# Four-layer cross-attention stack on one Trainium2 core: products that nothing reads in TensorE's waits of the last layer, and the join of two half sums moved ahead of three packings in layer 2

## The chip, the cores and the metric

One Trainium2 chip, one core. The metric is the time of the whole program on the device in microseconds (us). TensorE (PE, with its weight loads PEld), VectorE (DVE), ScalarE (ACT), GpSimd (POOL) and SyncE (SP) run their own streams of instructions and wait for each other on semaphores. SP issues nearly all loads.

## The reference

64 tokens of width 256 pass through four layers, each a cross attention over 6272 context rows, a self attention and a feed-forward, every one behind a layer norm and added to x:

```python
for l in range(4):
    x = x + xattn_l(_layernorm(x), ctx_2048)
    x = x + attn_l(_layernorm(x))
    x = x + ffn_l(_layernorm(x))
# layer 2, cross attention: one head, the 54 best scores of each token
scores = coef * jnp.einsum('bsd,bnd->bsn', x @ Wq.T, ctx)
scores = scores - jnp.max(scores, axis=-1, keepdims=True)
thr = jax.lax.top_k(scores, 54)[0][..., -1:]
att = jax.nn.softmax(jnp.where(scores < thr, -jnp.inf, scores), axis=-1)
out = jnp.einsum('bsn,bnd->bsd', att, ctx) @ W_o.T
# layer 2, feed-forward: 4-bit weights, unpacked and scaled before use
# layer 3, self attention: 16 heads, causal; projections with rotations
# layer 3, feed-forward: ternary weights, 8-bit activations, RMS norm between
```

All of it is float32, save the ternary feed-forwards, whose products are bfloat16.

## The kernel before, in words

Each engine has one function for each of the twelve steps (`l0x` to `l3f`), called in this order, so an engine's queue is written out by hand: what stands first in its function runs first, whatever is ready. The step's result is added to x by DVE, which then counts up `layers`.

**Scores in layer 2's cross attention (`l2x`).** The 6272 context rows are two halves of 25 and 24 tiles of 128. The first half's scores stand on partitions 0 to 63, the second half's on 64 to 127. They come in seven chunks of 512 columns (the last of 128). PE makes a chunk in one of three PSUM banks (L408); DVE scales it by `coef` into `sc_x` (L1269) and takes the eight best of each 64 columns (L1273). DVE then finds the 54th best of each token with rounds of `max` and `match_replace` (L1282 to L1316). In the middle of that it gives its candidates to PE, which swaps the halves (`l2x_cand`), and it ends with the threshold (`l2x_thr`).

**Work beside it.** PE makes 49 value tiles for layer 3 in the gaps of the layers ahead (L1409, two products each), and ACT copies each out (L1415). Tiles 19 to 27 stand behind the scores, tiles 28 to 34 behind the candidates. Behind tile 34 ACT waits for `l2x_thr` and takes the exponentials of the seven chunks (L1349).

**Weighted sum.** For each chunk DVE masks the exponentials (L1322, L1323), PE turns them (L425), DVE copies the turned block (L462), PE multiplies with the context rows (L440). The second of these products lets SP load the feed-forward's gate codes and their scales, the fourth those of up, the sixth those of down (1 MB each, into the space of context rows that are used up).

**Join.** Each half's sum stands on its own partitions. ACT copies the second half's out of PSUM (L450, `whole_half1_scalar`), PE moves it to partitions 0 to 63 (L446), DVE adds it to the first half's (L1335), PE turns the rows (L257) and projects them (L277), DVE unpacks the first codes (L1218 on, `codes_first_vector(0)`, which needs the first packing) and adds to x (L1339). In ACT's function the three packings of 4-bit codes (L1211, `pack_scalar`, each waiting for its load) stand ahead of L450:

```python
            pack_scalar()
            whole_half1_scalar("l2x")
```

**Layer 2's self attention (`l2a`)** opens on DVE with four copies that spread the key weights (L1423), then the norm. PE fills its waits there with value tiles 35 to 48.

**Layer 3.** After the cross attention's last product (L1849) PE turns `l3x_o` (L257), projects (L277, and L280 for the bias); `l3a` turns its input (L257), makes queries, keys and their rotated forms (L270, 16 products), values (L277), scores (L371), turns the probabilities (L377), makes the heads' sums (L384), turns (L257) and projects (L277); `l3f` turns (L257) and makes gate and up (L1146), turns the hidden rows (L1153) and makes down (L1159). Here PE has no value tiles left to fill waits. A float32 product shows as two records of PE. PSUM bank 5 is free from the last turned-out block of `l3x` on.

Of the kernel before, what the change touches and what calls it, by code (L numbers as in the profile page):

```python
# [15 lines left out]
I32 = mybir.dt.int32  # L16
# [100 lines left out]
def program(nc, dr, out):  # L117
    ctx = ExitStack()
    with ctx:
# [142 lines left out]
        def turn_vector(tag, dst=None):  # L262
            V.wait_ge(S("turned"), TURNS.index(tag) + 1)
            V.tensor_copy(ht[:, :, :] if dst is None else dst, ps[:, 6, 0:KC * T].rearrange("p (k t) -> p k t", k=KC)).then_inc(S("cols"), 1)

        def project_cols(bank, at, w, outs):

# [936 lines left out]
        codes4 = [w[:, 0:MLP // 4] for w in pk4]  # L1204
        part4 = scr[:, 5120:6144]

        def pack_scalar():

            for i in range(3):
                A.wait_ge(S(f"l2f_w{i}"), 32)  # L1210
                A.activation(codes4[i].bitcast(U8), pk4[i].bitcast(I32), ACT.Copy).then_inc(S("l2f_packed"), 1)  # L1211

        def codes_first_vector(i):

# [43 lines left out]
        def l2x_vector():  # L1258
            V.wait_ge(S("layers"), 6)
            norm_vector("l2x")  # L1260
            turn_vector("l2x_h")
            l2x_coef_vector()
            vlink(V.memset(sc_x[T:P, W1:W0], LOWEST))
            V.wait_ge(S("l2x_q"), 1)
            V.tensor_copy(ht[:, :, :].rearrange("p k t -> p (k t)"), ps[:, 0, 0:KC * T]).then_inc(S("l2x_q_sb"), 1)
            for i in range(NCH):
                V.wait_ge(S("whole_chunk"), NCH + i + 1)
                r = P if chunk_w(i, 1) > 0 else T
                V.tensor_scalar(sc_x[0:r, i * CHUNK:i * CHUNK + chunk_w(i, 0)], ps[0:r, i % 3, 0:chunk_w(i, 0)], coef[0:r], None,  # L1269
                                ALU.mult).then_inc(S("whole_chunk_out"), 1)  # L1270
                V.wait_ge(S("whole_chunk_out"), NCH + i + 1)
                for g in range(i * CHUNK // LOT, (i * CHUNK + chunk_w(i, 0)) // LOT):
                    ins = V.max(lot8[:, 8 * g:8 * g + 8], sc_x[:, g * LOT:(g + 1) * LOT])  # L1273
            vlink(ins)
            mxv = num("mxv", 2)[:, 0:1]
            V.tensor_reduce(mxv, lot8, X, ALU.max).then_inc(S("whole_max"), 1)
            eighth = num("eighth")
            vlink(V.tensor_reduce(eighth, lot8.rearrange("p (g e) -> p g e", e=8)[:, :, 7], X, ALU.max))
            src, dst = lot8, lot8_w
            for r in range(ROUNDS):  # L1280
                top = cand[:, 8 * r:8 * r + 8]
                vlink(V.max(top, src))  # L1282
                if r < ROUNDS - 1:
                    vlink(V.match_replace(dst, top, src, LOWEST))
                    src, dst = dst, src
            V.wait_ge(S("whole_max_other"), 2)
            vlink(V.tensor_tensor(mxv, mxv, ps[:, 7, 0:1], ALU.max))
            vlink(V.tensor_scalar(num("nmax"), mxv, -1.0, None, ALU.mult))

            V.tensor_tensor(eighth, eighth, cand[:, 8 * ROUNDS - 1:8 * ROUNDS], ALU.is_gt).then_inc(S("l2x_over"), 1)  # L1290
            V.wait_ge(S("l2x_over_sum"), 1)
            over = num("over").bitcast(I32)[0:1, :]
            vlink(V.tensor_copy(over, ps[0:1, 7, 8:9]))
            n_over = V.value_load(over, min_val=0, max_val=P)
            with V.If(n_over > 0):
                for r in range(ROUNDS):
                    whole = sc_x if r == 0 else work_x
                    top = cand[:, 8 * r:8 * r + 8]
                    V.max(top, whole).then_inc(S("l2x_search"), 1)
                    V.wait_ge(S("l2x_search"), 2 * r + 1)  # L1300
                    if r < ROUNDS - 1:
                        V.match_replace(work_x, top, whole, LOWEST).then_inc(S("l2x_search"), 1)
                        V.wait_ge(S("l2x_search"), 2 * r + 2)
            V.end_ifs()
            V.memset(num("dummy"), 0.0).then_inc(S("l2x_cand"), 1)
            V.wait_ge(S("l2x_cand_other"), 1)
            vlink(V.tensor_copy(cand[:, 8 * ROUNDS:16 * ROUNDS], ps[:, 7, 32:32 + 8 * ROUNDS]))
            best = num("best", 8)
            src, dst = cand, cand_w
            for r in range(ROUNDS):  # L1310
                vlink(V.max(best, src))
                if r < ROUNDS - 1:
                    vlink(V.match_replace(dst, best, src, LOWEST))
                    src, dst = dst, src
            thr = num("thr")
            V.tensor_scalar(thr, best[:, (TOPK - 1) % 8:(TOPK - 1) % 8 + 1], num("nmax"), None, ALU.add).then_inc(S("l2x_thr"), 1)  # L1316
            V.wait_ge(S("l2x_thr"), 1)

            def mask(i):
                V.wait_ge(S("l2x_exp"), i + 1)  # L1320
                part = slice(i * CHUNK, i * CHUNK + chunk_w(i, 0))
                vlink(V.tensor_scalar(sc_x[:, part], sc_x[:, part], num("nmax"), thr, ALU.add, ALU.is_ge))  # L1322
                V.scalar_tensor_tensor(sc_x[:, part], sc_x[:, part], 1.0, work_x[:, part], ALU.mult, ALU.mult,  # L1323
                                       accum_out=num("psums", NCH)[:, i:i + 1]).then_inc(S("whole_p"), 1)

            whole_pt_vector("l2x", mask)
            V.wait_ge(S("whole_p"), 2 * NCH)
            V.tensor_reduce(num("psum"), num("psums", NCH), X, ALU.add).then_inc(S("whole_psum"), 1)
            V.wait_ge(S("whole_total"), 2)
            rec = num("rec", 1, T)  # L1330
            vlink(V.reciprocal(rec, ps[0:T, 7, 16:17]))
            V.wait_ge(S("whole_pv"), 2 * NCH)
            vlink(V.tensor_scalar(hn[:, :], ps[0:T, 5, 0:D], rec, None, ALU.mult))
            V.wait_ge(S("whole_joined"), 2)
            V.scalar_tensor_tensor(hn[:, :], ps[0:T, 6, 0:D], rec, hn[:, :], ALU.mult, ALU.add).then_inc(S("rows"), 1)  # L1335
            turn_vector("l2x_o")
            codes_first_vector(0)
            V.wait_ge(*out_of("l2x"))
            V.tensor_tensor(x[:, :], ps[0:T, 0, 0:D], x[:, :], ALU.add).then_inc(S("layers"), 1)  # L1339

        def l2x_scalar():
            A.activation(num("egate"), cols[:, 8:9], ACT.Exp, scale=-1.0).then_inc(S("l2x_exps"), 1)
            A.activation(num("etau"), cols[:, 11:12], ACT.Exp).then_inc(S("l2x_exps"), 1)
            l3_values_scalar(17, 19)
            l3_values_scalar(19, 35)
            A.wait_ge(S("l2x_thr"), 1)
            for i in range(NCH):
                part = slice(i * CHUNK, i * CHUNK + chunk_w(i, 0))
                A.activation(work_x[:, part], sc_x[:, part], ACT.Exp, bias=num("nmax")).then_inc(S("l2x_exp"), 1)  # L1349
            pack_scalar()  # L1350
            whole_half1_scalar("l2x")

        def l2x_tensor():
            l3_values_tensor(17, 19)
# [60 lines left out]
                A.activation(val3[:, t, :, :], ps[:, value_bank(t), 0:D].rearrange("p (h d) -> p h d", h=H),  # L1415
                             ACT.Copy).then_inc(S("l3_val"), 1)

        def l2a_vector():
            V.wait_ge(S("layers"), 7)
            V.wait_ge(S("l2a_tern"), 5)  # L1420
            for r in range(2):
                for k in range(KC):
                    V.tensor_copy(wkr2[:, r, k], wk2[:, r, k].unsqueeze(2).to_broadcast([P, KVH, H // KVH, DH])).then_inc(S("l2a_wkr"), 1)  # L1423
            norm_vector("l2a", False)
            fake_quant(hn[:, :], hn[:, :], True, 1e-5, "rows")
            turn_vector("l2a_h")
# [15 lines left out]
        def l2a_scalar():  # L1442
            l3_values_scalar(NV_CUT[0], NV_CUT[1])
            A.wait_ge(S("attn_vp"), ATTNS.index("l2a") + 1)
            A.activation(v_sb[:, 0:64], ps[0:T, 1, 0:64], ACT.Copy, scale=num("l2a_sc2")[0:T, :]).then_inc(S("heads_v"), 1)
            l3_values_scalar(NV_CUT[1], NV_CUT[2])
            heads_scalar("l2a", lambda: l3_values_scalar(NV_CUT[2], NV_CUT[3]), lambda: l3_values_scalar(NV_CUT[3], NV_CUT[5]))

        def l2a_tensor():
# [308 lines left out]
        def l3x_tensor():  # L1758
# [88 lines left out]
            ins.then_inc(S("l3x_wturned"), 1)  # L1847
            M.wait_ge(S("l3x_o3"), 1)
            M.matmul(ps[0:T, 0, 0:P], swap[T:P, 0:T], odd3[T:P, :], start=True, stop=True).then_inc(S("l3x_odd"), 1)  # L1849
            turn_tensor("l3x_o")  # L1850
            M.wait_ge(*cols_of("l3x_o"))
            M.wait_ge(S("l3x_wt"), 2)
# [24 lines left out]
            heads_scalar("l3a")  # L1877

        def l3a_tensor():
            turn_tensor("l3a_h")  # L1880
            M.wait_ge(S("l3_w"), 80)
            M.wait_ge(*cols_of("l3a_h"))
# [1 line left out]
                ins = project_cols(0, i * KC * T, wa3[:, i], D)  # L1884
            ins.then_inc(S("attn_qk"), 1)
            project_rows(1, wa3[:, 4], 0, D).then_inc(S("attn_vp"), 1)
            heads_tensor("l3a", lambda h: slice(h * DH, (h + 1) * DH))
            turn_tensor("l3a_o")
            M.wait_ge(*cols_of("l3a_o"))
            project_rows(0, wa3[:, 5], 0, D).then_inc(S("projected"), 1)  # L1890
# [19 lines left out]
            ffn_scalar("l3f", ACT.Silu)  # L1910

        def l3f_tensor():
            ffn_tensor("l3f", ffn3)


# [193 lines left out]
```

## Time and profile before

| what | value |
|---|---|
| median of 3 runs | 604.01 us (599.68 to 608.98) |
| profiled execution, its own time | 605.73 us |
| its span in the profile | 603.9 us, 8593 instructions |
| busy share of the span | PE 77%, PEld 47%, DVE 61%, ACT 34%, POOL 4% |
| chain that ended last, by engine | PE 48%, DVE 25%, issue 16%, ACT 7%, DMA 2% |
| granted PE clock, mean of the span | 0.854 of full speed |

A row of the timeline or of the waits has the start and duration in us and in brackets how long the engine was idle before it and what released it. A clock of 1.00 is 2.4 GHz, 0.50 is 1.2 GHz. The profiled execution took 605.73 us in all, 1.8 us more than its span.

### The profile page before, as it was taken

The numbers are of one execution on the slowest core, as the hardware profiler recorded it, in microseconds if no ns is written. First come the engines' busy times: TensorE is split into PE (matmuls) and PEld (weight loads), VectorE is DVE, ScalarE is ACT, GpSimd is POOL, SyncE is SP. The second block draws the span as 40 slices with busy tenths as digits, with TensorE's granted clock in tenths as the row PEclk, the third lists the DMA queues.
The fourth block names the chain that finished last, engine by engine and source line by source line (L and its number), as shares of the span: only waits on it lengthen the run. The fifth ranks groups of instructions, "written<-read, shape, count | busy, mean of one in ns | idle before, by whom it ended". The sixth has DMA issues, their size and how long they took to land.

```text
span 603.9 us, 8593 instructions
## 1 busy us (share of the span) xinstructions
PE 467.1 (77%) x3236; PEld 283.9 (47%) x3236; DVE 365.4 (61%) x847; ACT 205.3 (34%) x489; POOL 23.3 (4%) x33
## 2 busy tenths in 40 slices
PE   2697979997957978779297768988888988867552
PEld 1255734453744653555075233544554555445421
DVE  4623238454267356864188675798688888761435
ACT  0020215421410250241213025666666667640110
POOL 0004600000000000000000000000000000000000
PEclk9987569999557998889589798999999999995555
DMA  8999957961500009306410035000000000000000
GB/s 282 367 346 418 262 202 258 352 237 54 227 0 0 4 32 331 96 2 257 161 35 1 1 133 202 1 1 2 1 1 2 3 1 2 1 2 0 1 0 4
DMA packets 27842, 64.62 MB, mean 107 GB/s; under 512 B 3991, under 2 KB 17208, under 8 KB 25626
## 3 DMA queue, kind: packets, MB, share of 16 engines
q1 hardware_dynamic: 27162, 63.34, 30.0%
q0 software_dynamic: 640, 0.74, 0.5%
q8 instruction: 26, 0.43, 0.3%
q14 instruction: 14, 0.11, 0.1%
HBM read 64.00 MB, written 0.07 MB: 106 GB/s over the span
## 4 chain that ended last, share of the span: by engine, by line
PE 48%; DVE 25%; issue 16%; ACT 7%; DMA 2%; POOL 1%; DVEq 0%; SPq 0%; POOLq 0%; ACTq 0%
PE ps L1781 4%; ACT scr L1717 4%; PE ps L1409 4%; DVE scr L1638 3%; PE ps L739 3%; PE ps L1792 3%; PE ps L1771 3%; PE ps L270 3%; PE ps L440 2%; PE ps L277 2%; PE ps L1804 2%; PE ps L1009 2%; PE ps L1514 2%; PE ps L757 2%; PE ps L761 2%
## 5 line engine op out<-in xcount | busy, mean ns | idle before, releaser
L1717 ACT ACTIVATE scr<-ps,scr 128x512 f32<-128x512 f32 (+1 forms) x104 | 68.4, 670 | 55.2 <-DVE scr L1639 45.8
L1638 DVE TENSOR_REDUCE scr<-ps 128x2 f32<-128x1024 f32 (+1 forms) x48 | 55.4, 1154 | 17.4 <-PE ps L1781 17.1
L1792 PE MATMUL ps<-cst,scr 128*128 128x128 f32 x392 | 53.8, 279 | 4.8 <-DVE w L1649 3.8
L1792 PEld LDWEIGHTS ps<-cst,scr 128*128 128x128 f32 x392 | 42.0, 141 | 29.5 <-issue 24.9
L1409 PE MATMUL ps<-kept,ctx_tm 128*128 128x256 f32 x196 | 49.5, 406 | 2.1 <-ACT ctx_v L1415 1.5
L1771 PE MATMUL ps<-ctx_tm,kept 128*128 128x512 f32 (+1 forms) x104 | 47.6, 581 | 0.0
L1409 PEld LDWEIGHTS ps<-kept,ctx_tm 128*128 128x128 f32 x196 | 38.2, 202 | 10.6 <-issue 2.1
L1415 ACT ACTIVATE ctx_v<-ps 128x256 f32<-128x256 f32 x49 | 18.7, 384 | 70.9 <-PE ps L1409 70.8
L1781 PE MATMUL ps<-w,scr 32*128 32x512 f32 (+1 forms) x208 | 29.3, 632 | 10.9 <-ACT scr L1717 9.6
L257 PE MATMUL ps<-cst,hn 64*128 64x64 f32 x36 | 7.2, 290 | 35.4 <-DVE hn L242 22.0
L408 PE MATMUL ps<-ctx_tm,ht 128*64 128x512 f32 (+1 forms) x104 | 26.1, 647 | 5.7 <-DMA ctx_tm<-in_ctx_t 5.2
L250 POOL TENSOR_TENSOR sm<-sm,half_m 64x1 f32<-64x1 f32 x13 | 7.1, 544 | 563.5 <-DVE sm L238 553.0
L739 PE MATMUL ps<-r,ht 128*64 128x384 f32 x128 | 26.1, 535 | 0.0
L257 PEld LDWEIGHTS ps<-cst,hn 64*128 64x128 f32 x36 | 4.3, 166 | 43.6 <-DVE hn L242 17.8
L1771 PEld LDWEIGHTS ps<-ctx_tm,kept 128*128 128x128 f32 x104 | 18.2, 196 | 13.2 <-issue 11.6
L1717 ACT ACTIVATION_READ_ACCUMULATOR scr<-ps,scr 128x1 f32 x104 | 22.0, 211 | 0.0
L1649 DVE COPY r<-ps 128x512 f32<-128x512 f32 (+1 forms) x26 | 17.2, 660 | 5.5 <-PE ps L1792 4.8
L462 DVE COPY w<-ps 128x512 f32<-128x512 f32 (+1 forms) x14 | 8.9, 634 | 19.0 <-PE ps L425 19.0
L408 PEld LDWEIGHTS ps<-ctx_tm,ht 128*64 128x64 f32 x104 | 9.2, 153 | 22.5 <-issue 14.9
L1649 DVE COPY w<-ps 128x512 f32<-128x512 f32 (+1 forms) x26 | 17.1, 658 | 3.2 <-PE ps L1792 2.7
L1708 ACT ACTIVATE w<-ps,cols 128x512 f32<-128x512 f32 (+1 forms) x26 | 17.4, 671 | 4.2 <-PE ps L1771 4.2
L674 DVE SCALAR_TENSOR_TENSOR w<-scr,ps 128x96 f32<-128x96 f32 x32 | 8.6, 311 | 15.6 <-ACT scr L708 15.4
(381 smaller groups left out, 827.3 us busy)
## 6 DMA issues: line engine op xcount, KB each, us to landing
r<-in_experts_in SPq DMA_DIRECT2D x16, 768.0 KB, 5.7
ctx_tm<-in_ctx_t SPq DMA_DIRECT2D x12, 512.0 KB, 9.5
ctx_v<-in_ctx SPq DMA_DIRECT2D x12, 512.0 KB, 8.8
r<-in_experts_out SPq DMA_DIRECT2D x16, 384.0 KB, 3.8
r<-in_ctx SPq DMA_DIRECT2D x12, 512.0 KB, 8.4
ctx_v<-in_l1x_w SPq DMA_DIRECT2D x1, 2560.0 KB, 14.1
r<-in_l3a_w SPq DMA_DIRECT2D x1, 1536.0 KB, 6.7
ctx_v<-in_l1x_w SPq DMA_DIRECT2D x1, 1280.0 KB, 12.2
```

The source lines that it names most:

```text
L270: ins = M.matmul(ps[:, bank, at + m * T:at + (m + 1) * T], w[:, k, m * P:(m + 1) * P], ht[:, k, :], start=k == 0, stop=k == KC - 1)
L408: ins = M.matmul(ps[half * T:(half + 1) * T, i % 3, 0:w], q[:, k, :], ctx_t[:, k, n0:n0 + w], start=k == 0, stop=k == KC - 1)
L739: ins = M.matmul(ps[c * T:(c + 1) * T, g % 2, 0:EG * EI], ht[:, k, :], ring_in[:, g % SLOTS, k, c * EG * EI:(c + 1) * EG * EI], start=k == ...
L1409: ins = M.matmul(ps[:, value_bank(t), 0:D], ctx_t[:, k, t * P:(t + 1) * P], wkv3[:, 1, k, :], start=k == 0, stop=k == KC - 1)
L1415: A.activation(val3[:, t, :, :], ps[:, value_bank(t), 0:D].rearrange("p (h d) -> p h d", h=H), ACT.Copy).then_inc(S("l3_val"), 1)
L1638: vlink(V.tensor_reduce(gmax3[:, 2 * i:2 * i + 2], scores, X, ALU.max, negate=True))
L1649: V.tensor_copy(pt3[u % 2][:, j, 0:width3(u)], ps[:, 4, 0:width3(u)]).then_inc(S("l3x_pt_dve"), 1)
L1708: A.activation(keys3[u % 2][:, 0:width3(u)], ps[:, 6, 0:width3(u)], ACT.Identity, bias=cols[:, 6 + u % 2:7 + u % 2]).then_inc(S("l3_key"), 1)
L1717: A.activation(prob3[u % 2][:, j, 0:width3(u)], ps[:, j, 0:width3(u)], ACT.Exp, bias=nrun3[:, g, h:h + 1], accum_out=sums3[:, g, h:h + 1]) ...
L1771: ins = M.matmul(ps[:, 6, 0:width3(u)], wkv3[:, 0, k, m * P:(m + 1) * P], ctx_t[:, k, n0:n0 + width3(u)], start=k == 0, stop=k == KC - 1)
L1781: ins = M.matmul(ps[:, j, 0:width3(u)], qx3[r, u % 2, :, :].rearrange("p h t -> p (h t)"), keys3[u % 2][r, 0:width3(u)], start=True, stop= ...
L1792: ins = M.transpose(ps[:, 4 + j % 2, i * P:(i + 1) * P], prob3[u % 2][:, j, i * P:(i + 1) * P], ident)
```

## The change

Seven edits. (1) ACT, not DVE, scales the score chunks; it does so ahead of its value copies 19 to 27. (2) ACT's exponentials wait for the candidates (`l2x_cand`), not for the threshold, and are mixed with value copies 28 to 33. (3) The join's copy stands ahead of the packings in ACT's function. (4) Two packings follow it; the third moves into `l2a`, ahead of the heads' exponentials. (5) DVE's four key-weight copies move from the start of `l2a` to the place where DVE waits for the join. (6) `keep_streaming(n)` issues n float32 products of the all-ones block with 256 columns of the constants into bank 5. (7) It is called six times in layer 3, 29 products in all.

```diff
+        def keep_streaming(n, cols=256):
+            for _ in range(n):
+                M.matmul(ps[:, 5, 0:cols], ones[:, :], cst[:, 0:cols], start=True, stop=True)
...
-        def pack_scalar():
-            for i in range(3):
-                A.wait_ge(S(f"l2f_w{i}"), 32)
-                A.activation(codes4[i].bitcast(U8), pk4[i].bitcast(I32), ACT.Copy).then_inc(S("l2f_packed"), 1)
+        def pack_scalar(i):
+            A.wait_ge(S(f"l2f_w{i}"), 32)
+            A.activation(codes4[i].bitcast(U8), pk4[i].bitcast(I32), ACT.Copy).then_inc(S("l2f_packed"), 1)
...
@@ l2x_vector
             for i in range(NCH):
-                V.wait_ge(S("whole_chunk"), NCH + i + 1)
-                r = P if chunk_w(i, 1) > 0 else T
-                V.tensor_scalar(sc_x[0:r, i * CHUNK:i * CHUNK + chunk_w(i, 0)], ps[0:r, i % 3, 0:chunk_w(i, 0)], coef[0:r], None,
-                                ALU.mult).then_inc(S("whole_chunk_out"), 1)
                 V.wait_ge(S("whole_chunk_out"), NCH + i + 1)
...
             vlink(V.tensor_scalar(hn[:, :], ps[0:T, 5, 0:D], rec, None, ALU.mult))
+            key_weights_vector()
             V.wait_ge(S("whole_joined"), 2)
...
@@ l2x_scalar
             l3_values_scalar(17, 19)
-            l3_values_scalar(19, 35)
-            A.wait_ge(S("l2x_thr"), 1)
+            A.wait_ge(S("l2x_q_sb"), 1)
+            for i in range(NCH):
+                A.wait_ge(S("whole_chunk"), NCH + i + 1)
+                r = P if chunk_w(i, 1) > 0 else T
+                A.activation(sc_x[0:r, i * CHUNK:i * CHUNK + chunk_w(i, 0)], ps[0:r, i % 3, 0:chunk_w(i, 0)], ACT.Copy,
+                             scale=coef[0:r]).then_inc(S("whole_chunk_out"), 1)
+            l3_values_scalar(19, 28)
+            A.wait_ge(S("l2x_cand"), 1)
             for i in range(NCH):
                 part = slice(i * CHUNK, i * CHUNK + chunk_w(i, 0))
                 A.activation(work_x[:, part], sc_x[:, part], ACT.Exp, bias=num("nmax")).then_inc(S("l2x_exp"), 1)
-            pack_scalar()
+                if i >= 1:
+                    l3_values_scalar(27 + i, 28 + i)
+            l3_values_scalar(34, 35)
             whole_half1_scalar("l2x")
+            pack_scalar(0)
+            pack_scalar(1)
...
+        def key_weights_vector():
             V.wait_ge(S("l2a_tern"), 5)
             (the four copies, out of l2a_vector)
...
@@ l2a_scalar
             l3_values_scalar(NV_CUT[1], NV_CUT[2])
+            pack_scalar(2)
             heads_scalar("l2a", ...)
...
@@ l3x_tensor, after the product L1849
+            keep_streaming(5)
             turn_tensor("l3x_o")
...
@@ l3a_tensor
+            keep_streaming(4)
             turn_tensor("l3a_h")
...
-            heads_tensor("l3a", lambda h: slice(h * DH, (h + 1) * DH))
+            keep_streaming(3)
+            heads_tensor("l3a", lambda h: slice(h * DH, (h + 1) * DH), lambda: keep_streaming(8), lambda: keep_streaming(1))
...
@@ l3f_tensor
+            keep_streaming(8)
             ffn_tensor("l3f", ffn3)
```

In `heads_tensor` the eight stand behind the scores L371, the one behind the turned probabilities L377.

## Rows read from the trace of the kernel before

**Rows 1.** Windows by stage: us, busy of PE, PEld, DVE, ACT, POOL, then PEclk, DMA, GB/s

```profile
544.00:579.10 35.10, 24.10 (x107) 18.22 (x106) 10.23 (x25) 1.60 (x3) 0.54 (x1) 0.50 0.00 0
```

**Rows 2.** Waits between 285.9 and 303: us in total, times, longest

```profile
PE ps L446 <- ACT l_small L450: 11.5, 1, 11.5
```

**Rows 3.** Timeline of the join in layer 2: start, us, engine, line, instruction

```profile
283.27 1.91 ACT L1211 ACTIVATE r<-r 128x2048 uint8<-128x2048 int32 x1 [14.51 <-DMA r<-in_l2f_gate_scales]
...
283.55 2.37 PE L440 MATMUL ps<-r,w 128*64 128x256 f32 x18
...
295.09 1.91 ACT L1211 ACTIVATE r<-r 128x2048 uint8<-128x2048 int32 x1 [4.38 <-DMA r<-in_l2f_down_scales]
...
298.68 0.47 DVE L1335 SCALAR_TENSOR_TENSOR hn<-ps,sm,hn 64x256 f32<-64x256 f32 x1 [11.99 <-PE ps L446]
...
302.66 0.90 DVE L1423 COPY scr<-w 128x256 f32<-128x256 f32 x4
```

**Rows 4.** Timeline of the scores in layer 2

```profile
230.00 12.62 PE L408 MATMUL ps<-ctx_tm,ht 128*64 128x512 f32 x52 [0.50 <-DVE ht L1265]
...
243.43 1.12 DVE L1273 MAX8 w<-scr 128x8 f32<-128x64 f32 x8
...
245.21 0.57 DVE L1276 TENSOR_REDUCE sm<-w 128x1 f32<-128x400 f32 x1
```

**Rows 5.** The page's groups: xcount, busy, mean ns, idle before

```profile
L1708 ACT ACTIVATE w<-ps,cols 128x512 f32<-128x512 f32 (+1 forms) x26 | 17.4, 671 | 4.2 <-PE ps L1771 4.2
```

**Rows 6.** Timeline from the candidates to the first turn in layer 2

```profile
258.11 6.27 PE L1409 MATMUL ps<-kept,ctx_tm 128*128 128x256 f32 x28
...
265.52 0.55 DVE L1322 TENSOR_SCALAR scr<-scr,sm 128x512 f32<-128x512 f32 x1 [2.30 <-ACT scr L1349]
...
266.86 0.65 PE L425 MATMUL ps<-cst,scr 128*128 128x128 f32 x4 [2.47 <-DVE scr L1323]
```

**Rows 7.** Windows of two stretches of layer 2, as rows 1

```profile
246.00:250.40 4.40, 4.40 (x14) 3.64 (x15) 4.18 (x10) 0.77 (x2) 0.00 (x0) 0.62 0.04 12
...
268.00:274.00 6.00, 5.95 (x26) 3.41 (x28) 3.64 (x9) 0.77 (x2) 0.00 (x0) 0.50 0.01 3
```

**Rows 8.** Timeline of PE in layer 3's self attention and feed-forward

```profile
543.71 0.33 PE L257 MATMUL ps<-cst,hn 64*128 64x64 f32 x2 [2.79 <-DVE hn L294]
544.42 1.97 PE L277 MATMUL ps<-scr,ht 128*64 128x256 f32 x4 [0.38 <-DVE ht L264]
...
549.84 0.47 PE L257 MATMUL ps<-cst,hn 64*128 64x64 f32 x2 [2.41 <-DVE hn L242]
550.79 7.06 PE L270 MATMUL ps<-ht,r 128*128 128x64 f32 x32 [0.48 <-DVE ht L264]
...
561.19 3.67 PE L371 MATMUL ps<-scr 128*128 128x64 f32 x16 [1.44 <-DVE scr L338]
569.44 1.92 PE L377 MATMUL ps<-cst,scr 128*64 128x128 f32 x8 [4.58 <-DVE scr L352]
572.13 3.59 PE L384 MATMUL ps<-scr 64*64 64x16 f32 x32 [0.77 <-DVE scr L356]
...
583.30 0.47 PE L257 MATMUL ps<-cst,hn 64*128 64x64 f32 x2 [4.24 <-DVE hn L294]
584.22 3.62 PE L1146 MATMUL ps<-r,ht 128*64 128x512 bf16 x8 [0.45 <-DVE ht L264]
```

**Rows 9.** Timeline of PE in layer 2's self attention

```profile
308.10 1.97 PE L270 MATMUL ps<-ht,w 128*128 128x64 f32 x16 [0.48 <-DVE ht L264]
...
322.24 1.06 PE L377 MATMUL ps<-cst,scr 128*64 128x128 f32 x8 [0.28 <-DVE scr L352]
...
324.94 2.04 PE L384 MATMUL ps<-scr 64*64 64x16 f32 x32 [0.77 <-DVE scr L356]
...
331.47 1.08 PE L277 MATMUL ps<-w,ht 128*64 128x256 f32 x4 [0.38 <-DVE ht L264]
```

**Rows 10.** Windows around layer 0's heads, as rows 1

```profile
78.10:81.80 3.70, 2.85 (x8) 1.01 (x8) 0.70 (x2) 0.00 (x0) 0.00 (x0) 0.73 0.25 100
```

More of the change, by code:

```diff
@@ L1416, in l3_values_scalar @@
                              ACT.Copy).then_inc(S("l3_val"), 1)
-        def l2a_vector():
-            V.wait_ge(S("layers"), 7)
+        def key_weights_vector():
             V.wait_ge(S("l2a_tern"), 5)
@@ L1423, in l2a_vector @@
                     V.tensor_copy(wkr2[:, r, k], wk2[:, r, k].unsqueeze(2).to_broadcast([P, KVH, H // KVH, DH])).then_inc(S("l2a_wkr"), 1)
+        def l2a_vector():
+            V.wait_ge(S("layers"), 7)
             norm_vector("l2a", False)
```

## The prediction

> **What bounds the kernel now.** I read the page first: PE leads both the busy shares and the chain that ended last, and its slices of granted clock fall to half of full speed at the very end. So I looked at windows by stage. From 544.0 to 579.1 the granted clock is 0.50, that is 1.2 GHz, from start to end, with PE busy 24.1 of 35.1 us [rows 1]: there the work is PE's at half speed, and DVE's between. The view of waits then shows one wait that is out of scale in layer 2: L446, the product that moves the second half's sum, waits 11.5 us for ACT [rows 2]. The timeline tells why: ACT is through its first packing at 285.2, the last product of the weighted sum ends at 283.55 + 2.37 = 285.92 (call it E), but the third packing begins only at 295.09, when its load has landed, and the join's copy stands behind it in ACT's queue [rows 3]. Nothing else works meanwhile: DVE was free from 298.68 - 11.99 = 286.69 on.
>
> **Layer 2, the join.** Before, DVE's addition (L1335) starts at 298.68, E + 12.76. After, ACT's copy runs at E, L446 behind it is through by about E + 1.2 (estimate: 0.46 between the copy's start and L446, as between 297.00 and 297.46, and half of L446's 1.1, or all of it without loss). DVE meanwhile ends its scaling at E + 0.77 and makes the four key-weight copies, 0.90 [rows 3], so it adds at E + 1.75: 11.0 us earlier. From this addition to the former place of the copies 3.98 us pass (302.66 - 298.68), unpacking the first codes among them. That needs the first packing: its load had landed at E - 2.65, and both its request and E hang on the same products, so it is there; copy and packing end at E + 0.4 + 1.91 = E + 2.3, and the unpacking is due at about E + 2.9. Behind it the copies' 0.90 are gone from the path. Together 11.9. The order of SP's loads stays: the packings' loads follow the same products, and the two for layer 3 that wait for the end of this step only move with it. The third packing stands in `l2a` ahead of the heads' exponentials; its load landed at 295.06, E + 9.1, and the turned probabilities L377 (322.24, E + 24 after the shift) with 4.58 us of softmax ahead show that the exponentials are wanted near E + 20, so it is hidden. Were the load late, each us past E + 18 would cost one.
>
> **Layer 2, scores and exponentials.** PE makes the chunks from 230.00 to 242.62, and DVE reaches its first reduction behind them (L1276) at 245.21, since it scales and takes maxima by itself; eight maxima alone take 1.12 [rows 4]. ACT is idle there. An ACT pass over 512 columns of PSUM takes 0.67 [rows 5], so behind the last full chunk (242.2, estimate: the last four of 52 records are narrow) come 0.7 + 1.12 + some 0.4 for the last two maxima: 244.5, a gain of 0.7; the bounds are 0 and the 2.6 to PE's end. ACT's value copies now stand behind its scaling; PE's tiles wait for the same chunks anyway. Next, DVE idles 2.30 us behind the threshold, from 263.2, until ACT has its first exponentials at 265.52, and the first turn (L425) follows at 266.86 [rows 6]. After, exponentials and value copies run beside the search for the threshold. The mask takes 1.34 as before, so the turn could start at 263.2 - 0.7 + 1.34 = 263.85; PE's seven tiles end at 264.38 - 0.7 = 263.7 if ACT keeps pace. ACT has seven exponentials and six copies ahead of tile 34, at 0.67 and 0.45 some 7.4 us, and starts at about 257.1: 264.5 at worst for the copy, and a turn at 265.5. I take 263.9, gain 3.0, with bounds 1.3 and 3.8 (if PE is at full clock for tiles 19 to 27, and the candidates come 0.8 earlier).
>
> **Layer 2, the clock of the weighted sum.** PE pauses 2.47 us ahead of the first turn [rows 6], and from 268.0 to 274.0 it is busy 5.95 us at a clock of 0.50 [rows 7]. After, the value tiles reach to the turn, and the clock should stay at 1.00. Half of 5.95 is 2.97; I take 2.7, since DVE's mask and copy bind the first chunk. Bounds 0 and 3.0. Layer 2 in sum: 11.9 + 3.0 + 2.7 = 17.6.
>
> **Layer 3, the price of a filler.** The trace has no such product, but a stream of the same shape: 28 records of L1409, two per product, in 6.27 us [rows 6], 0.45 each at full clock and 0.90 at half. At full clock each group fits its wait: 5 x 0.45 = 2.24 in 2.79 (ahead of the turn at 543.71), 1.79 in 2.41, 1.34 in 1.44 plus 0.9 that the values' projection then saves, 3.58 in 4.58, 0.45 in 0.77, 3.58 in 4.24 [rows 8]. So they cost nothing while the clock holds. At half they overrun by 1.2 + 1.3 + 2.6 + 0.1 + 3.0 = 8.2.
>
> **Layer 3, what full clock gives.** The turn at 543.71 takes 0.33, still at full clock; the next takes 0.47 [rows 8]. The same products stand in `l2a` between value tiles, at full clock: 16 records of L270 in 1.97, L377 in 1.06, L384 in 2.04, L277 in 1.08 [rows 9]. Hence: the projection at 544.42 with its bias product, six records of which four save 0.89: 1.3. Three turns at 0.14: 0.4. L270 7.06 to 3.9: 3.15. L371, 16 records like those of L270: 3.67 to 1.97, 1.7. L377 0.85, L384 1.55, the second projection 0.9. L1146, of which the first half lets the gate start: a quarter of 3.62, 0.9. Sum 10.75. The end, behind the gate, has no fillers and stays as it is.
>
> One loss I count. In layer 0 the same end of a self attention (heads' sums, turn, projection) has no other work for PE, and the clock was down inside that window: 0.73 over 78.1 to 81.8 [rows 10]. In layer 3 one filler and L384's narrow products stand there. If the clock falls, the projection's 0.89 is lost, and the eight fillers behind it begin at half: the stream of L1409 from 246.1 was at 0.62 over 4.4 us [rows 7], so at half for about 3.2 us, 3.6 fillers; the other 4.4 take 2.0; 5.2 in a wait of 4.24 overruns by 0.95. Bounds 0 and 1.85; I take 1.7, near the case seen. Layer 3 in sum: 9.05.
>
> The turned probabilities L377 and the three turns L257 are transposes, and the rows have L377 in 1.92 at half and in 1.06 at full [rows 8, 9]. The Trainium skill (TensorE: Matmul & The Clock Gate, Part 4: PE-mode transpose) says that the clock's full setting does not engage for transposes. By that rule their 0.85 + 0.4 would not be gained, and the sum would give 578.7 in place of 577.4. The trace disagrees, and the rows decide.
>
> **Sum.** 605.73 - 17.6 - 9.05 = 579.1 against the profiled execution's own time (its span is 603.9, and 1.83 lie around it). The median of the runs shown is 1.7 below that execution, so I forecast 577.4.
>
> **Rivals.**
>
> *The clock falls early in layer 3*, between the projection and L270. For it: L270 at half, 7.06 us of unbroken work, did not bring the clock back [rows 1, 8]. Against: in `l2a` the same work held it [rows 9]. Price: 3.15 + 1.7 for L371 + 1.3 of overrun = 6.1, so 583.5. Chance 0.15.
>
> *Layer 2 gives the join alone*, as ACT, with scaling, exponentials and copies in one queue, is late for the turn. For it: 264.5 above is worked out against it. Against: ACT is idle while the scores run. Price 5.7, 583.1. Chance 0.13; with the one before, 589, 0.05.
>
> *The fillers do not do what they are for*: products of one block of constants leave the clock at half. Nothing in the trace speaks for it; the like stream of L1409 brought it up. Then layer 3 loses 8.2 in place of gaining 9.05: 605.7 - 17.6 + 8.2 = 596.3, 594.6 on the median's scale. Chance 0.04.
>
> *Slower*: the third packing, now in the middle of ACT's queue in `l2a`, waits for its load with the exponentials behind it, and with them PE and DVE. It is neutral up to E + 18 and takes back everything, 26.6 us, from E + 45 on; the load landed at E + 9.1. At E + 50 it would give 609. Chance 0.01.
>
> **How the numbers follow.** Forecast 577.4, chance 0.62, by itself 572 to 583: layer 2's bounds (11.9 + 1.3 to 11.9 + 6.8) and the loss of 0 to 1.85 in layer 3 give 573 to 582, and the runs shown scatter by 4 to 5 us about their median. The range reaches up into the first two rivals: 571 to 586. About 2% (12 us) can be told from no change here. Faster by more: all but the last two rivals and part of the 589 case, 0.94; same 0.05; slower 0.01.
>
> **What would show it.** Right: L446's wait for ACT gone; the norm of `l2a` some 17 us earlier; the first turn L425 near 264 and L425 at 0.66 throughout; L270 in layer 3 in about 3.9 us; a clock of 1.00 from 544 to the heads' sums. Wrong: L270 in 7 us, a turn that waits for PE behind a filler, or a DVE that waits for ACT's scaling or packing.

## The result, and the profile after

The changed kernel takes 578.41 us (median of 4 runs, 577.91 to 580.85) where the kernel before takes 603.71 (4 runs, 599.68 to 608.98): a ratio of 0.961, with a 95% interval of 0.9553 to 0.9668. The ratios in this document are worked out from the fast executions alone, so they are not quite the quotient of the two medians. The forecast was 577.4, with 571 to 586. The profiled execution took 578.03, its span is 575.9, so 28.0 us are gone from the span; the medians lie 25.3 apart. The account below is of the two profiled executions.

Lines were added, so their names have moved: L408 is now L413, L425 L430, L440 L445, L446 L451, L450 L455, L270 L275, L277 L282, L371 L376, L377 L382, L384 L389, L1335 L1336, L1409 L1420, L1146 L1151, L1153 L1158, L1159 L1164. The fillers are L269. In the other runs some names differ by a few lines.

First layer 2, in the timeline (start, us, engine, line):

```profile
231.19 10.95 PE L413 MATMUL ps<-ctx_tm,ht 128*64 128x512 f32 x52 [0.50 <-DVE ht L1269]
...
243.92 0.57 DVE L1276 TENSOR_REDUCE sm<-w 128x1 f32<-128x400 f32 x1
...
261.57 0.55 DVE L1322 TENSOR_SCALAR scr<-scr,sm 128x512 f32<-128x512 f32 x1
...
262.91 0.66 PE L430 MATMUL ps<-cst,scr 128*128 128x128 f32 x4 [0.20 <-DVE scr L1323]
...
279.11 0.38 ACT L455 ACTIVATE l_small<-ps 64x256 f32<-64x256 f32 x1 [15.97 <-PE ps L445]
...
279.51 3.90 ACT L1215 ACTIVATE r<-r 128x2048 uint8<-128x2048 int32 x2
279.54 0.64 PE L451 MATMUL ps<-l_small,cst 64*64 64x256 f32 x2 [0.41 <-ACT l_small L455]
279.87 0.90 DVE L1434 COPY scr<-w 128x256 f32<-128x256 f32 x4
280.69 0.47 DVE L1336 SCALAR_TENSOR_TENSOR hn<-ps,sm,hn 64x256 f32<-64x256 f32 x1
...
283.00 5.41 PE L1420 MATMUL ps<-kept,ctx_tm 128*128 128x256 f32 x16
288.34 0.33 PE L257 MATMUL ps<-cst,hn 64*128 64x64 f32 x2
```

The product that moves the half sum waits 0.41 us for ACT in place of 11.5 [rows 2], and it takes 0.64, not 1.11, since the clock is still up. ACT copies as soon as the sum's last product (L445) ends at 279.07, and packs behind that; DVE has its key copies in that gap and adds at 280.69, E + 1.62, where it was E + 12.76 [rows 3]. Ahead of it DVE starts to mask with no wait for ACT, where it stood 2.30 us [rows 6], and the first turn follows 18.99 us behind L1276 in place of 21.65 [rows 4, 6]. The last two rows are four of layer 3's value tiles (16 records) and, right behind them with no pause, the turn of `l2a`'s input.

Then PE in layer 3's last part:

```profile
521.64 2.42 PE L269 MATMUL ps<-cst,ones 128*128 128x256 f32 x10
524.50 0.34 PE L257 MATMUL ps<-cst,hn 64*128 64x64 f32 x2 [0.43 <-DVE hn L299]
525.22 1.08 PE L282 MATMUL ps<-scr,ht 128*64 128x256 f32 x4 [0.38 <-DVE ht L264]
...
526.80 1.99 PE L269 MATMUL ps<-cst,ones 128*128 128x256 f32 x8
529.28 0.33 PE L257 MATMUL ps<-cst,hn 64*128 64x64 f32 x2 [0.49 <-DVE hn L242]
530.09 4.84 PE L275 MATMUL ps<-ht,r 128*128 128x64 f32 x32 [0.47 <-DVE ht L264]
534.86 1.97 PE L282 MATMUL ps<-r,ht 128*64 128x256 f32 x4
536.76 2.83 PE L269 MATMUL ps<-cst,ones 128*128 128x256 f32 x6
539.42 1.90 PE L376 MATMUL ps<-scr 128*128 128x64 f32 x16
541.15 3.67 PE L269 MATMUL ps<-cst,ones 128*128 128x256 f32 x16
545.89 1.06 PE L382 MATMUL ps<-cst,scr 128*64 128x128 f32 x8 [1.07 <-DVE scr L357]
...
552.00 3.72 PE L269 MATMUL ps<-cst,ones 128*128 128x256 f32 x16
556.32 0.33 PE L257 MATMUL ps<-cst,hn 64*128 64x64 f32 x2 [0.60 <-DVE hn L299]
557.11 1.91 PE L1151 MATMUL ps<-r,ht 128*64 128x512 bf16 x8 [0.45 <-DVE ht L264]
```

and its granted clock by windows (us, busy of PE, PEld, DVE, ACT, POOL, then PEclk, DMA, GB/s):

```profile
526.00:530.10 4.10, 3.13 (x15) 1.86 (x13) 1.85 (x6) 0.00 (x0) 0.55 (x1) 1.00 0.00 0
530.10:533.00 2.90, 2.90 (x24) 2.90 (x25) 0.00 (x0) 0.00 (x0) 0.00 (x0) 0.92 0.00 0
533.00:535.00 2.00, 2.00 (x11) 1.88 (x11) 0.03 (x1) 0.00 (x0) 0.00 (x0) 0.50 0.03 8
535.00:539.40 4.40, 4.40 (x10) 2.80 (x11) 3.01 (x8) 0.38 (x1) 0.00 (x0) 0.50 0.00 0
539.40:541.00 1.60, 1.60 (x16) 1.57 (x15) 0.00 (x0) 0.00 (x0) 0.00 (x0) 1.00 0.00 0
...
546.00:556.00 10.00, 8.49 (x64) 6.54 (x64) 4.31 (x14) 0.59 (x1) 0.54 (x1) 1.00 0.00 0
```

Five of the six groups of fillers end with PE idle behind them, waiting for DVE, so they cost nothing. One does not: the three ahead of the scores (536.76) run right up to L376. The clock had gone to half inside the queries L275, which take 4.84 us, not the 3.9 of the forecast. Values and fillers go at half too, and only at 539.4 the clock is back. From there it holds through heads, turn and projection to the gate.

The account of the 28.0 us, each stretch from the start of one instruction to the start of the next named one:

| stretch | before | after | gain | forecast |
|---|---|---|---|---|
| layer 2: scores L408 to L1276 | 15.21 | 12.73 | 2.48 | 0.7 |
| to the first turn L425 | 21.65 | 18.99 | 2.66 | 2.3 |
| to the end E of the weighted sum | 19.07 | 16.16 | 2.91 | 2.7 |
| to `l2a`'s turn L257 | 21.36 | 9.27 | 12.09 | 11.9 |
| `l2a`'s turns, to `l2f`'s | 28.79 | 28.79 | 0 | 0 |
| `l2f`, to `l3x`'s first turn | 22.42 | 21.05 | 1.37 | 0 |
| `l3x`, to the turn of `l3x_o` | 185.21 | 186.33 | -1.12 | 0 |
| to the turn of `l3a_h` | 6.13 | 4.78 | 1.35 | 1.3 |
| to `l3a`'s scores L371 | 11.35 | 10.14 | 1.21 | 3.3 |
| to the turn of `l3a_o` | 15.04 | 10.86 | 4.18 | 4.1 |
| to `l3f`'s turn | 7.07 | 6.04 | 1.03 | -0.7 |
| to the hidden turn L1153 | 13.90 | 12.90 | 1.00 | 1.0 |

With 1.19 us by which the scores start later after (231.19 against 230.00; nothing ahead of them was changed), the gains of 29.16 make the 28.0. The forecast column splits its terms at these marks: 3.3 is L270's 3.15 and a turn, and -0.7 is 0.9 for the projection and 0.14 for a turn, less the counted loss of 1.7.

### The profile page after: what moved, and what is told of

It is laid out like the page before. It is cut to its first block, busy times and chain, and to the rows that moved or that the text cites. A ratio compares the mean times of both kernels' runs of the same rounds, so it can differ in the third digit from the quotient of the medians.

```text
span 575.9 us, 8709 instructions
## 1 busy us (share of the span) xinstructions
PE 465.0 (81%) x3294; PEld 287.0 (50%) x3294; DVE 361.1 (63%) x840; ACT 209.2 (36%) x496; POOL 23.4 (4%) x33
## 4 chain that ended last, share of the span: by engine, by line
PE 50%; DVE 24%; issue 17%; ACT 7%; POOL 1%; DMA 1%; DVEq 0%; POOLq 0%; SPq 0%; ACTq 0%
PE ps L1796 5%; ACT scr L1732 4%; PE ps L1420 4%; DVE scr L1653 4%; PE ps L744 4%; PE ps L1807 3%; PE ps L1786 3%; PE ps L275 3%; PE ps L282 2%; PE ps L445 2%; PE ps L413 2%; PE ps L1819 2%; PE ps L1014 2%; PE ps L762 2%; PE ps L766 2%
## 5 line engine op out<-in xcount | busy, mean ns | idle before, releaser
L1807 PEld LDWEIGHTS ps<-cst,scr 128*128 128x128 f32 x392 | 42.3, 141 | 30.0 <-issue 25.3
L1420 PE MATMUL ps<-kept,ctx_tm 128*128 128x256 f32 x196 | 49.7, 407 | 2.1 <-ACT ctx_v L1426 1.5
L1420 PEld LDWEIGHTS ps<-kept,ctx_tm 128*128 128x128 f32 x196 | 38.2, 202 | 10.4 <-ACT ctx_v L1426 2.1
L413 PE MATMUL ps<-ctx_tm,ht 128*64 128x512 f32 (+1 forms) x104 | 24.3, 605 | 6.0 <-DMA ctx_tm<-in_ctx_t 5.3
L257 PE MATMUL ps<-cst,hn 64*128 64x64 f32 x36 | 6.7, 274 | 27.2 <-DVE hn L242 19.4
L744 PE MATMUL ps<-r,ht 128*64 128x384 f32 x128 | 25.3, 521 | 0.0
L257 PEld LDWEIGHTS ps<-cst,hn 64*128 64x128 f32 x36 | 4.0, 155 | 34.2 <-DVE hn L242 15.5
L413 PEld LDWEIGHTS ps<-ctx_tm,ht 128*64 128x64 f32 x104 | 8.8, 143 | 21.4 <-issue 14.1
```

Source lines behind the costliest of these rows:

```text
L413: ins = M.matmul(ps[half * T:(half + 1) * T, i % 3, 0:w], q[:, k, :], ctx_t[:, k, n0:n0 + w], start=k == 0, stop=k == KC - 1)
L744: ins = M.matmul(ps[c * T:(c + 1) * T, g % 2, 0:EG * EI], ht[:, k, :], ring_in[:, g % SLOTS, k, c * EG * EI:(c + 1) * EG * EI], start=k == ...
L1420: ins = M.matmul(ps[:, value_bank(t), 0:D], ctx_t[:, k, t * P:(t + 1) * P], wkv3[:, 1, k, :], start=k == 0, stop=k == KC - 1)
L1807: ins = M.transpose(ps[:, 4 + j % 2, i * P:(i + 1) * P], prob3[u % 2][:, j, i * P:(i + 1) * P], ident)
```

## The experiments

My theory after the result: two independent halves, layer 2's waits and layer 3's clock; inside the second one a loss at the queries, made by the pause and the narrow products there. The rivals: layer 3 gains because layer 2 changed the state in which it is reached; the loss is the queries' own and no filler helps; fillers cost nothing wherever they stand.

**e1_layer2** is the change with its 29 fillers left out.

```diff
-            keep_streaming(...)
...
```

> The change without its 29 fillers. Theory (the two halves add): the layer 2 edits are worth what stands in the traces between L408 and the norm of l2a, 17.6 to 19 us, and layer 3 stays at half clock as before: 603.7 - 18.3 = 585.4, with L275 (the queries and keys of layer 3) at 7.06 and the stretch from L1864 to L1158 (hidden rows turned) at 56.7 as before. Rival (part of the gain in layer 2 is luck of the clock in this one trace, since the scores' 52 records took 10.95 after and 12.62 before at the same work): about 15 us, 589.

588.67 us, ratio 0.9724 (0.9667 to 0.9781), that is 16.2 less than before and near the 589 of the rival, not the 585.4 of the theory. Part of it is what the rival said: the scores' stretch took 14.31 here, where the changed kernel's profile has 12.73. Layer 3 is as before: from 526.50 to 570.90 the clock is at 0.50. But layer 2's self attention took 26.30 us from turn to turn, not 23.45, which no theory had expected. Windows and two rows of this run:

```profile
286.40:291.00 4.60, 2.68 (x22) 2.17 (x21) 3.96 (x9) 0.38 (x1) 0.00 (x0) 1.00 0.26 91
291.00:297.80 6.80, 6.80 (x28) 6.03 (x28) 4.42 (x9) 0.69 (x2) 0.00 (x0) 0.50 0.00 0
...
526.50:570.90 44.40, 28.49 (x118) 20.05 (x118) 14.23 (x39) 3.07 (x5) 1.08 (x2) 0.50 0.00 0
```

```profile
283.12 3.72 PE L1420 MATMUL ps<-kept,ctx_tm 128*128 128x256 f32 x16
...
288.29 0.33 PE L257 MATMUL ps<-cst,hn 64*128 64x64 f32 x2 [1.45 <-DVE hn L299]
```

The value tiles ran at full clock here, 3.72 us in place of 5.41, so PE had to wait 1.45 us for the turn. The queries begin 0.81 us behind that turn, and at 291.0 the clock falls in the midst of them, as at layer 3's queries.

**e2_fillers** is the kernel before with the 29 fillers alone.

```diff
+            keep_streaming(...)
...
```

> The kernel before with the 29 fillers alone. Theory (they add): 8.8 us, as the stretch from the last product of the cross attention to the turn of the hidden rows took 47.9 after and 56.7 before: 594.9. Rival (the fillers pay only because layer 2 shifted the rest): 0 to 3 us, 601 to 604. Rival (the fall of the clock within L275 is bound to its place): L275 is again near 4.8 us and the three fillers behind the values again reach up to the scores L376; if it is chance, L275 takes 3.9 here and the gain is near 11.

594.79 us, ratio 0.985 (0.9783 to 0.9917), 10.05 less. Its queries lose the clock too:

```profile
546.46 5.67 PE L275 MATMUL ps<-ht,r 128*128 128x64 f32 x32 [0.47 <-DVE ht L264]
...
553.96 1.97 PE L269 MATMUL ps<-cst,ones 128*128 128x256 f32 x6
555.76 1.89 PE L376 MATMUL ps<-scr 128*128 128x64 f32 x16
...
568.34 5.41 PE L269 MATMUL ps<-cst,ones 128*128 128x256 f32 x16
573.68 0.33 PE L257 MATMUL ps<-cst,hn 64*128 64x64 f32 x2
```

16.2 and 10.05 make 26.2, the whole change 25.3: the halves add up within the width of their intervals. The last two rows are an overrun that the forecast did count. The clock falls behind the heads at 568.5, eight fillers take 5.41 us and no idle time is left ahead of the turn. That stretch takes 7.06, as before, not 6.04 as in the changed kernel's profile.

**e3_join** is the kernel before with the join's order, the moved packing and the moved key copies alone.

```diff
-            pack_scalar()
             whole_half1_scalar("l2x")
+            pack_scalar(0)
+            pack_scalar(1)
...
```

> Of layer 2 only the order of ACT's queue (join, then two packings, the third in l2a) and the place of DVE's key-weight copies; scores and exponentials as before, no fillers. Theory: E to the norm of l2a falls from 17.6 to about 5.3 us, so 12.3 us, 591.4, and nothing else moves. Rival (the join is only worth it together with early exponentials, since the loads of the packings are late otherwise): under 9 us, and ACT or DVE waits for a load behind the join.

591.30 us, ratio 0.9793 (0.9732 to 0.9855), 13.5 less. The addition comes at E + 1.62 and `l2a`'s turn 9.22 behind E, as in the whole change. The weighted sum itself took 17.62, against 19.07 before, though nothing in it was touched.

**e10_scores** is the other part of layer 2: ACT scales and takes the exponentials early; the join keeps its old order.

```diff
-            A.wait_ge(S("l2x_thr"), 1)
+            A.wait_ge(S("l2x_cand"), 1)
...
             pack_scalar()
             whole_half1_scalar("l2x")
```

> Of the change only the scaling on ACT and the early exponentials, with the packings ahead of the join and no fillers: the complement of e3. Theory: the stretch from L1276 to the first turn falls from 21.65 to 19.0, the weighted sum from 19.07 to 15.8 or 16.2 as the clock stays at 1.00, the scores gain 0.8, and the join keeps its wait for the third packing, whose load moves with the products: 6 us, 597.7. Rival (the packings' loads do not move along, so the join comes no earlier): 0 to 2 us.

599.0 us (10 runs), ratio 0.9916 (0.9881 to 0.9951), 4.6 less. Rows of this run:

```profile
258.07 6.27 PE L1414 MATMUL ps<-kept,ctx_tm 128*128 128x256 f32 x28
264.55 0.66 PE L425 MATMUL ps<-cst,scr 128*128 128x128 f32 x4 [0.21 <-DVE scr L1319]
...
292.32 1.11 PE L446 MATMUL ps<-l_small,cst 64*64 64x256 f32 x2 [11.54 <-ACT l_small L450]
```

The turn stands right behind the value tiles, the weighted sum takes 16.16, and from 264 to 281 the clock is 1.00. The join's wait of 11.5 us is there in full. With e3's 13.5 that is 18.1, against e1's 16.2; in e1's profile `l2a` lost 2.85. The two edits in e10, and the order of ACT's queue and the key copies in e3, were not run apart: they are told apart by stretches alone.

**e4_mid** puts two fillers between queries and keys of layer 3.

```diff
+                if i == 2:
+                    keep_streaming(2)
```

> The change with two more fillers between the queries and the keys of layer 3 (in the middle of L275's 32 records). Theory (the narrow products of L275 by themselves do not hold the clock, and the change lost 2.1 us there): the clock stays at 1.00 from 526 to the scores, 16 + 16 records take 3.9 us and the fillers 0.9, the scores L376 start 8.1 us after L275 in place of 9.33, and the whole is 1.2 us faster: 577.2. Rival (the fall was chance of where the clock was looked at): the two cost their 0.9: 579.3, or the clock falls in another place.

```profile
530.76 1.97 PE L275 MATMUL ps<-ht,r 128*128 128x64 f32 x16 [0.47 <-DVE ht L264]
532.57 1.08 PE L269 MATMUL ps<-cst,ones 128*128 128x256 f32 x4
533.49 1.89 PE L275 MATMUL ps<-ht,r 128*128 128x64 f32 x16
...
536.32 1.56 PE L269 MATMUL ps<-cst,ones 128*128 128x256 f32 x6
538.72 2.00 PE L376 MATMUL ps<-scr 128*128 128x64 f32 x16 [0.84 <-DVE scr L343]
```

The queries hold the clock, and the three fillers fit their gap again, with 0.84 us to spare. `l3a` takes 19.73 from turn to turn, not 20.99. The time does not show it: 579.40, ratio 0.9597 (0.9551 to 0.9642), the rival's 579.3 and not 577.2. In this run's profile `l2a` lost the clock at 289.6 and took 25.83, but that execution was the fastest of the six (577.30), so what held back the median is not shown.

**e5_gap** closes the pauses of 0.47 behind the two input turns of the self attentions instead, with one filler each.

```diff
             turn_tensor("l2a_h")
+            keep_streaming(1, bank=2)
...
             turn_tensor("l3a_h")
+            keep_streaming(1)
```

> The change with one more filler in layer 3's self attention and one in layer 2's, each in the 0.47 us between the turn of the step's input (L257) and the queries' products. Theory (the clock is lost in the queries' and keys' products in either step when nothing full stands close ahead of them, as it fell in their midst in the change's trace and in layer 2's in two of the other traces): the clock stays at 1.00 through both, the stretch from the turn to the scores falls in layer 3 from 10.1 to about 8.0 us, layer 2's from its turn to the next stays at 23.5, and the whole is near 576. Rival (one product is too little, only a group in the middle helps): the clock falls as in the change, no difference, 578.4 to 579.

```profile
531.46 0.70 PE L269 MATMUL ps<-cst,ones 128*128 128x256 f32 x2
532.00 3.76 PE L275 MATMUL ps<-ht,r 128*128 128x64 f32 x32
...
552.01 5.13 PE L269 MATMUL ps<-cst,ones 128*128 128x256 f32 x16
557.07 0.33 PE L257 MATMUL ps<-cst,hn 64*128 64x64 f32 x2
```

All 32 records in 3.76, and `l3a` in 18.86: this loss needs the pause, and the queries alone do not bring it. It needs the row of narrow products as well, since e4 left the pause open and broke up the row. But now the clock falls behind the heads, at 551.5, and the eight fillers take 5.13. 578.39, ratio 0.9564 (0.9518 to 0.961): as the change, not the 576 expected.

**e6_over** doubles the fillers behind layer 3's scores to 16.

```diff
-            heads_tensor("l3a", ..., lambda: keep_streaming(8), ...)
+            heads_tensor("l3a", ..., lambda: keep_streaming(16), ...)
```

> The change with 16 in place of 8 fillers behind layer 3's scores (L376), where PE waits 4.58 us for the softmax. It prices a filler whose cover is gone. Theory: 16 x 0.448 = 7.2 us stand in a wait of 4.58, the turned probabilities come 2.6 us later, 581.0. Rival (a filler costs less, as its records overlap with what follows): under 1 us. Rival (their price is the half-clock one): 16 x 0.9 = 14.4, 9.8 us later.

The fillers took 7.13 us, and L382 starts 6.80 behind the end of the scores with no idle time ahead of it, not 4.58: eight more fillers cost (7.13 - 3.67) / 8 = 0.43 each, 2.22 of which fell on the path. So a filler beyond its gap is paid for; the 1.07 us that the change leaves there is what it had to spare. 579.69, ratio 0.9602 (0.9556 to 0.9648); 581.0 was expected, and the time alone does not stand clear of the change's.

**e7_end** puts 20 fillers behind the gate and up products, where PE idles 10.20 us.

```diff
+            behind_gate()
...
-            ffn_tensor("l3f", ffn3)
+            ffn_tensor("l3f", ffn3, behind_gate=lambda: keep_streaming(20))
```

> The change with 20 more fillers behind gate and up of the last feed-forward, where PE waits 10.2 us for DVE and ACT. Theory: 20 x 0.448 = 9.0 fit, the clock stays at 1.00 to the end, L1158 falls from 1.11 to 0.7 and L1164 from 1.92 to 1.06: 1.3 us, 577.1. Rival (so long a row of products slows DVE or ACT beside it, by PSUM or SBUF): the 10.2 us between L1151 and L1158 grow and eat the gain.

```profile
563.98 8.90 PE L269 MATMUL ps<-cst,ones 128*128 128x256 f32 x40
574.24 0.71 PE L1159 MATMUL ps<-cst,scr 64*128 64x64 f32 x8 [1.36 <-DVE scr L299]
575.63 1.06 PE L1165 MATMUL ps<-r,scr 128*64 128x256 bf16 x8 [0.69 <-ACT scr L1174]
```

The hidden turn takes 0.71 in place of 1.11, down 1.06 in place of 1.92, and the stretch is 1.26 shorter; the 10.2 us of DVE and ACT ahead of it stay as they were. In this profile, the slowest of the five executions, `l2a` took 27.50. 578.35, ratio 0.9584 (0.9538 to 0.9629): the 1.26 does not show in the time, where 577.1 was expected.

**e8_l2f** puts seven fillers ahead of layer 2's feed-forward, behind the wait for the last value copy.

```diff
+            M.wait_ge(S("l3_val"), NT)
+            keep_streaming(7)
             turn_tensor("l2f_h", parity=True)
-            M.wait_ge(S("l3_val"), NT)
```

> The change with seven fillers ahead of the turn of layer 2's feed-forward, where PE waits 3.54 us; the wait for the last value copy moves ahead of them. Theory: L1529, 8.46 at a clock that begins at half, takes about 6.9, the turn 0.33 in place of 0.50: 1.6 us, 576.8. Rival (DVE, which unpacks the third codes beside it, is what the step waits for): L1529 is faster, but the stretch to the turn of l3x stays at 21 us, no gain.

The step's first products (L1530, in the changed kernel L1529) take 7.09 in place of 8.46, and the stretch 19.63 in place of 21.05. 576.62, ratio 0.9542 (0.9492 to 0.9591), near the 576.8 expected, with `l2a` at 26.45 in its profile.

**e9_all** has e5, e7 and e8 at once, five fillers behind layer 2's scores, and three and two around the turns of `l2x_o` and `l3a_o`. Those beside the turns of `l2x_o` and `l2a_h` write another bank, 2.

```diff
+            keep_streaming(2, bank=2)
             turn_tensor("l2x_o")
+            keep_streaming(1, bank=2)
...
```

> The change with more fillers wherever the runs so far lost the clock: one behind the input's turn of either self attention (as in e5), seven ahead of layer 2's feed-forward (e8), 20 behind the last gate and up (e7), and new: five behind layer 2's scores, two ahead of and one behind the turn in layer 2's join, one on either side of the turn behind layer 3's heads. Theory (each loss of clock has its place and its price, and they add): 2.1 in layer 3's queries, 1.3 at the end, 1.4 in layer 2's feed-forward, 0.9 for value tiles 19 to 27, and on average 1.2 for layer 2's self attention and 0.5 behind the heads: 7 us under the change, 571.5. Rival (the clock only falls in another place, which the fillers do not reach): 575 to 578.

575.05, ratio 0.9525 (0.9494 to 0.9557), not the 571.5 expected; it is the rival's 575 to 578. In `l2a` the one filler behind the turn did not help: PE had paused 1.32 us ahead of that turn, the clock fell at 289.8, and the stretch took 27.50. The two around the turn of `l3a_o` did not help either: the clock fell at 549.3, the stretch took 7.63. Layer 3's queries held the clock, in 3.76.

**e11_again** is the change itself, beside e9 and e10.

> The change itself once more, as a yardstick on the same chip for e9 and for the scatter: 578 to 580, with the clock falling in layer 2's self attention in some executions (2.4 to 4 us) and in others not.

578.63, ratio 0.9587 (0.9556 to 0.9618). Its profile differs from the first in where the clock falls: L275 took 5.74, and behind the heads the clock fell at 554.0, so that stretch took 7.06. The scores of layer 2 took 14.42 from L413 to L1276, not 12.73. `l2a` took 23.45.

**e12_best** is e9 with three fillers ahead of `l2a`'s turn, and without the two around that of `l3a_o`.

```diff
+            keep_streaming(3, bank=2)
             turn_tensor("l2a_h")
+            keep_streaming(1, bank=2)
```

> e9 with three fillers more ahead of the turn of layer 2's self attention, where PE waited 1.32 us for DVE, and without the two beside the turn behind layer 3's heads, which stood at half clock and cost up to 0.6. Theory (in e9 the clock fell in layer 2's queries and keys because PE had paused just ahead of the turn): the stretch from that turn to the next is 23.5 and not 27.5, and the median is 573 to 574. Rival (the fall there does not hang on that pause): 26 to 27.5 again, 575.

573.98 (6 runs, 572.36 to 577.1), ratio 0.9509 (0.9466 to 0.9553), an interval that lies below that of e11, though by little. Windows:

```profile
279.00:286.50 7.50, 7.50 (x33) 5.24 (x31) 5.95 (x18) 4.24 (x6) 0.54 (x1) 1.00 0.92 346
286.50:291.50 5.00, 4.96 (x42) 4.54 (x41) 3.99 (x4) 0.00 (x0) 0.00 (x0) 1.00 0.05 18
291.50:306.00 14.50, 11.41 (x83) 9.29 (x84) 13.25 (x22) 5.79 (x11) 0.00 (x0) 1.00 0.01 1
306.00:309.70 3.70, 3.70 (x13) 2.96 (x13) 3.46 (x8) 0.38 (x1) 0.00 (x0) 0.54 0.00 0
```

PE is busy from the join to the queries and the clock stays at 1.00 through them. It falls behind the heads' sums, for 3.4 us, and `l2a` takes 24.09. Layer 3's queries took 3.76 again.

## Why the prediction was right, and where it was wrong

*The join* was right in mechanism and size: forecast 11.9, seen 12.09, and e3 shows it alone. The first packing was there in time, and the third cost nothing in `l2a`, 23.45 before and after.

*Scores and exponentials.* The turn was forecast at 263.9 and came at 262.91, from scores that began 1.19 later. Of the scores' stretch the forecast was 0.7, and the table has 2.48. Rows 4 have 52 records of the scores in 12.62 us, since their start ran at half; in the profile after the same products take 10.95. That is 1.7 of the 2.48, and not the change's: e11, the same program, took 14.42. Of the eleven profiles in which ACT scales, five (e1, e4, e10, e11, e12) took 14.31 to 14.42, a gain of 0.8 to 0.9, and six (the first one and e5 to e9) took 12.73; the three in which DVE scales took 15.11 to 15.21. So the step was right where a part of the scores runs at half on both sides, and the rest is luck. The step to the first turn gained 2.66 in this profile and 3.55 in e10, where the clock did not fall in the tiles behind the scores; I had 2.3 and a bound.

*The clock of the weighted sum* was right: 2.91 for 2.7. Without early exponentials the stretch took 19.07, 19.02 (e2) and 17.62 (e3), so half of the gain can come by where the clock happens to fall; with them it was 15.75 to 16.17 in all eleven profiles.

*The price of a filler* was right, 3.67 / 8 = 0.46 for 0.45, and at half 2.83 / 3 = 0.94 for 0.90.

*What failed* is the step "L270 7.06 to 3.9: 3.15", with the claim that the groups "cost nothing while the clock holds". It does not hold through the queries: the stretch from `l3a`'s turn to the scores gained 1.21, not 3.3. The clock fell inside L275 in all six profiles of this order of products (the change twice, e2, e6, e7, e8), at 4.80 to 5.74 us for L275. I had reasoned from `l2a`, where the same products hold the clock [rows 9], but there it had come back at 305.1, only 3.0 us ahead of them. In layer 3 it was up for long, and the turn with its pauses of 0.49 and 0.47 stands ahead. The rival for this place had the clock falling before L270 and not returning for L371 (6.1); what came was a fall in its midst and a return at L376, for 2.1. e4 and e5 show the cause: with work in between, or without the pause, L275 takes 3.9 and 3.76, and the 3.76 came again in e9 and e12, which have e5's filler.

*The loss that I counted* behind the heads, 1.7, did not come in the profile shown, where the stretch gained 1.03. With these fillers it came in six others (e2, e5, e6, e7, e11, e12), where the stretch took 6.94 to 7.07: some 1.0 more than 6.04, and not 1.7. I had added the projection's whole loss to the fillers' overrun, but these did not come together: in e2 the projection took 1.08 and the fillers 5.41, in e6 1.97 and 4.38. Layer 3 in sum gained 8.77 for 9.05, from two errors against each other: 2.1 lost where I had nothing, 1.7 saved where I had a loss. Layer 2 gained 20.1 for 17.6 in these two executions, and 16.2 by the medians of e1. That the total fits so well is in part luck.

*The transposes.* L382 took 1.06 us at a granted clock of 1.00, and 1.92 at half [rows 8]. The Trainium skill (TensorE: Matmul & The Clock Gate, Part 4: PE-mode transpose) says that the full setting does not engage for transposes. The trace does not agree where other work has brought the clock up, and the measurement decides; e7 shows it too, 0.71 against 1.11 for the hidden turn. Whether transposes alone would bring the clock up, no run here tests.

*What is left open.* `l2f` gained 1.37 and `l3x` lost 1.12 in the profile shown, with no edit in them; in e11, the same program, they took 22.31 and 185.20, so it is not the change. Why the clock falls at other places in other executions of one program, no run here settles.

## What to carry to other kernels

When a small copy ends a long wait, look at what stands ahead of it in its engine's own queue: here a packing that waited for a load held back 12 us, and reordering, with the key copies in its gap, brought them (e3). Products that nothing reads can keep the clock up in waits, but price them at both levels of the clock, and put them at each pause ahead of narrow products, the short ones behind a turn too; one behind the turn did not help in `l2a` while 1.32 us ahead of the turn stayed open. A wait that is removed also changes the clock in which the next stage begins, so read the granted clock of the stages behind the edit as well.

## What the runs showed of the hardware that was not expected

Taking the join's wait away puts `l2a` at risk. With the wait, PE stood idle, the clock went to half and came back at 301.1 to 305.1, just ahead of the queries: `l2a` took 23.46 in all three such profiles (before, e2, e10). With the early join and no filler ahead of `l2a`'s turn, the queries lost the clock in five profiles of ten (e1, e4, e7, e8, e9), for 2.4 to 4.05 us, and kept it in the other five (the change twice, e3, e5, e6). The traces tell these apart. In the five that kept it, the clock had already fallen around the value tiles ahead of the turn; these ran on to the turn with no pause, and the clock was back at 1.00 ahead of the queries (286.8 in the changed kernel). In the five that lost it, the value tiles ran at full clock, PE paused 1.32 to 1.45 us ahead of the turn, and the clock fell in the queries. Three fillers in that pause kept it in the one profile with them (e12), with the tiles at full clock. `l2a`'s loss stands in the profiles of e4 and e7; whether it is what hid their gains in the medians is not shown.

A pause of 0.47 us cost more than its length: closing it in layer 3 saved 20.99 - 18.86 = 2.1 us. The clock that fell behind it took 1.08 in the queries (4.84 against 3.76) and 0.89 in the values (1.97 against 1.08), and the fillers at half then ran up to the scores.
